# Up products by halves, one engine for the copies of WMID, the first half's down products ahead of the last up products

## The chip, the cores and the metric

One Trainium2 chip, 8 cores. Each core works on one batch element (256 tokens of 128 features) and holds its own copy of all weights; the cores don't talk to each other. The metric is the device time of the slowest core, in microseconds (us), as the median of several executions.

## What is computed

The reference, cut to what matters (x is 8 x 256 x 128, hidden width 512, 16 heads of 8):

```python
def ffn(x):
    h = x @ W_exp + b_exp                  # 128 -> 512
    h = butterfly(h, up_weights)           # 9 stages, each a 2x2 mix of pairs
    h = gelu(h + up_bias)
    h = butterfly(h, down_weights)
    return h @ W_con + b_con + down_bias   # 512 -> 128
def attn(x):                               # causal, softmax in 16 heads
    Q, K, V = x @ WQ + bQ, x @ WK + bK, x @ WV + bV
    return sum over heads of softmax(mask(Q K^T / sqrt(8))) V @ WO, + 16 * bO
x = x + 0.5 * ffn(layernorm(x))
x = x + attn(layernorm(x))
x = x + 0.5 * ffn(layernorm(x))
```

## The kernel before

A butterfly is linear, so the kernel folds both butterflies into the weights once, at its start, and uses the folded weights in both ffn layers. A butterfly's nine stages are split into four fine ones and three coarse ones inside a block of 128, and two between the four blocks (chunks c = 0 to 3).

**The stage that the change touches** runs from the start to about 19 us:
- TensorE does WARMUP warm-up products (a constant against itself, into P[2], read by nobody), then waits for the matrices.
- VectorE expands the tables into E_UP and E_BOTH and builds M_FINE[0] and M_COARSE[0] (128 x 512 each, all four chunks in one instruction); GpSimd builds M_FINE[1] and M_COARSE[1] for the down side, once VectorE has done both of its own (`m_up_ready`, 2).
- TensorE multiplies M_FINE[0] with WEXP (four chunks, "MID", line 861); two chunks share a PSUM bank. ScalarE copies the first bank to WMID (line 458), VectorE the second (line 664). TensorE multiplies M_COARSE[0] with WMID (line 871).
- ScalarE scales (PART, line 463), VectorE adds (UP7, line 677); TensorE does the last up stage with diagonal matrices made by ScalarE (DIAG, line 449), into WUP_BANK (line 889). Ahead of the fourth of these products it transposes both halves (u = 0, 1: 128 tokens each) of the normalised x, XN (line 886). ScalarE copies WUP (two copies) and XNT.
- TensorE makes the product of the two down matrices (line 878), ScalarE copies it to PROD_DOWN (line 486). The down side between the blocks: ScalarE scales WCON (PARTD, line 467), VectorE adds (DN8, line 682), GpSimd scales DN8 (PARTD, line 399, four instructions), VectorE adds (DN7, line 707). TensorE multiplies PROD_DOWN with DN7 ("fold_down", line 920), VectorE copies to WDN times 0.5 (line 712).
- The ffn of layer 0: `up(0, u, k)` (line 901) four chunks per half, Gelu by ScalarE (line 492), `down(0, u, k)` (line 910) four chunks per half, accumulated. VectorE adds the residual (line 719), takes the moments, GpSimd raises the variance to -1/2 (line 369), VectorE normalises (line 615), TensorE does WARM_LN[0] warm-up products meanwhile and then transposes (line 855).

A product in float32 shows in the profile as two TensorE instructions; four chunks are x8.

The order on each engine is written by hand, and every engine takes its instructions in that order. On TensorE: up of half 0, fold_down of both pairs, up of half 1, then

```python
            for u in range(U):
                for k in range(C):
                    down(0, u, k)
```

The chunks of up and Gelu go in the order CHUNKS = [0, 2, 1, 3], those of down in layer 0 in the order 0, 1, 2, 3: `down(0, u, 1)` waits for the third Gelu of its half, `down(0, u, 3)` for the fourth. In layer 0, `up(0, 1, k)` writes the bank that `up(0, 0, k)` wrote and waits for that chunk's Gelu. On ScalarE, BQS and WQS (the scaled query bias and weights, for the attention) come after the second WUP copy and ahead of PROD_DOWN. On VectorE, DN8[0] comes ahead of the two normalised halves of x.

What follows (attention from 19 to 46 us, the second ffn to 52 us, the output) isn't touched.

Of the kernel before, what the change touches and what calls it, by code (L numbers as in the profile page):

```python
# [8 lines left out]
ALU = mybir.AluOpType  # L9
# [4 lines left out]
S, D, H = 256, 128, 16  # L14
# [31 lines left out]
FINE = 4  # L46
# [12 lines left out]
WARMUP = 10  # L59
WARM_LN = (7, 1, 2)  # L60
# [60 lines left out]
def build(nc, x, tables, w_exp, w_con, w_qk, w_v, w_o, cols, rows, out):  # L121
    ctx = ExitStack()
    with ctx:
# [107 lines left out]
        mid_dve = sem("mid_dve")  # L231
# [14 lines left out]
        wdn_ready = sem("wdn_ready")  # L246
# [89 lines left out]
        def _(pool):  # L336
# [49 lines left out]
            pool.wait_ge(m_up_ready, 2)  # L386
# [47 lines left out]
        def _(act):  # L434
# [22 lines left out]
            act.wait_ge(mid_done, 1)  # L457
            act.activation(WMID[:, 0:2, :].rearrange("p c e -> p (c e)"), MID_BANK[0][:, 0:2 * (D + 1)], ACT.Copy).then_inc(mid_act, 1)
            diagonals(DIAGONALS[6:])
# [13 lines left out]

            act.wait_ge(wcon_in, 16)
            for cc in range(2):
                for c8 in range(2):
                    down8(c8, cc)
            copy_wup(0)
            act.wait_ge(xnt_done, U)
            act.activation(XNT[:, :], P[4][:, 0:S], ACT.Copy).then_inc(xnt_ready, U)  # L480
            copy_wup(1)
            act.activation(BQS[:, :], COL[:, COL_BQ:COL_BQ + STACKS], ACT.Copy, scale=SCALE).then_inc(biases_ready, 1)
            act.wait_ge(wqk_in, 16)
            act.activation(WQS[:, :, :], WQK[:, 0:STACKS, :], ACT.Copy, scale=SCALE).then_inc(wqs_ready, 1)
# [10 lines left out]
            for u in range(U):  # L495
                for k in range(C):
                    gelu(0, u, k)
# [90 lines left out]
        def _(dve):  # L588
# [43 lines left out]
            def both_level(n):  # L632
# [4 lines left out]
                if n > 1:  # L637
# [15 lines left out]
            dve.tensor_tensor(M_FINE[0][:, :, :, :],  # L653
                              E_UP[FINE - 2][:, :].rearrange("p (c b) -> p c b", c=C).unsqueeze(2).to_broadcast([128, C, NA, NB]),
                              IN_A[:, :].unsqueeze(1).unsqueeze(3).to_broadcast([128, C, NA, NB]), ALU.mult).then_inc(m_up_ready, 1)
            dve.wait_ge(e_both_ready, COARSE - 1)
            dve.tensor_tensor(M_COARSE[0][:, :, :, :],
                              E_BOTH[COARSE - 2][:, 0:C * NA].rearrange("p (c a) -> p c a", c=C).unsqueeze(3).to_broadcast([128, C, NA, NB]),
                              IN_B[:, :].unsqueeze(1).unsqueeze(1).to_broadcast([128, C, NA, NB]), ALU.mult).then_inc(m_up_ready, 1)
# [26 lines left out]
            for u in range(U):  # L686
                normalise(0, u)
# [152 lines left out]
        def _(pe):  # L840
# [25 lines left out]
            for c in range(C):  # L866
                if c == 0:
                    pe.wait_ge(mid_act, 1)
                elif c == 2:
                    pe.wait_ge(mid_dve, 1)  # L870
# [326 lines left out]
```

## Time and profile before

| | |
|---|---|
| median of 2 runs | 56.05 us (56.01 to 56.1) |
| the profiled execution's own time | 55.74 us |
| its span (first to last instruction, slowest core) | 54.2 us |
| spans of the 8 cores | 53.4 to 54.2 us |
| TensorE busy in the span | 47.9 us (88%) |
| VectorE, ScalarE, GpSimd busy | 33.5, 36.8, 24.9 us |

The time is 1.5 us more than the span: what lies ahead of the first and behind the last instruction. All rows below are of core 3, whose span is 54.2 us, unless another core is named. Times in them count from the start of the core's span. PE is TensorE's products, PEld its weight loads, DVE VectorE, ACT ScalarE, POOL GpSimd.

### The profile page before, as it was taken

What the parts mean: (1) busy time and instruction counts of PE and PEld (TensorE: products, weight loads), DVE (VectorE), ACT (ScalarE), POOL (GpSimd) and SP (SyncE); (2) the same over time, 40 slices, a digit from 0 to 9 for tenths busy, and PEclk for the clock granted to TensorE, in tenths of its full rate; (3) what the DMA queues carried; (4) which work ended last, traced back from release to release, by engine and by line L of the source; (5) the groups of instructions that cost most, each with busy time, mean ns of one, the idle gap of its engine ahead of it and who ended that gap; (6) DMA issues with size and microseconds to landing.
All of it is one profiled execution on the core that took longest, in us unless ns stands there. A gap on an engine that the chain in (4) does not pass through costs nothing.

```text
span 54.2 us, 1456 instructions; the slowest of 8 cores (53.4 to 54.2 us)
## 1 busy us (share of the span) xinstructions
PE 47.9 (88%) x352; PEld 33.7 (62%) x352; DVE 33.5 (62%) x106; ACT 36.8 (68%) x109; POOL 24.9 (46%) x56
## 2 busy tenths in 40 slices
PE   1999487999999979987999999999988998999920
PEld 1331475588998357844667668667874765599910
DVE  0516966997325726799969955994995775622020
ACT  0825779779589229779989769889779737273800
POOL 3796079798890612999999810000000006070000
PEclk9999999999999999999999999999999999999999
DMA  0394994000000000000000000000000000000101
GB/s 0 89 273 111 264 235 161 33 6 0 0 6 18 0 0 0 0 0 0 8 13 12 13 3 12 0 0 0 0 0 18 0 0 0 0 0 6 48 0 48
DMA packets 1720, 1.87 MB, mean 34 GB/s; under 512 B 368, under 2 KB 1200, under 8 KB 1712
## 3 DMA queue, kind: packets, MB, share of 16 engines
q1 hardware_dynamic: 1568, 1.76, 12.1%
q8 instruction: 3, 0.05, 0.4%
q14 instruction: 5, 0.04, 0.3%
q10 hardware_dynamic: 144, 0.02, 0.3%
HBM read 1.58 MB, written 0.13 MB: 32 GB/s over the span
## 4 chain that ended last, share of the span: by engine, by line
PE 68%; DVE 8%; ACT 6%; issue 6%; DMA 6%; DVEq 0%; ACTq 0%
PE P L1013 10%; PE P L910 8%; PE P L992 7%; PE P L901 7%; PE P L1031 7%; DMA TAB<-tables 6%; PE P L844 4%; PE P L889 4%; PE P L989 3%; PE P L920 2%; PE P L1043 2%; PE P L1060 2%; ACT PX L537 2%; PE P L878 2%; PE P L1052 2%
## 5 line engine op out<-in xcount | busy, mean ns | idle before, releaser
L537 ACT ACTIVATE PX<-P,NM 128x128 f32<-128x128 f32 (+1 forms) x32 | 11.3, 421 | 1.6 <-DVE NM L760 1.2
L369 POOL TENSOR_TENSOR RS<-MV,HALF 128x1 f32<-128x1 f32 x4 | 2.2, 558 | 17.1 <-DVE MV L611 17.1
L760 DVE TENSOR_REDUCE NM<-P 128x2 f32<-128x512 f32 (+2 forms) x13 | 8.3, 645 | 2.8 <-PE P L992 2.6
L420 POOL TENSOR_SCALAR KM<-KS,HM 128x128 fp32r<-128x128 f32 (+1 forms) x12 | 8.4, 720 | 2.1 <-DVE KS L732 2.1
L992 PE MATMUL P<-KM,QP 128*128 128x512 f32 (+1 forms) x26 | 9.1, 435 | 0.0
L844 PE MATMUL P<-const-bfloat16-1.0 128*128 128x512 bf16 x23 | 8.0, 487 | 1.1 <-PEq L1157 1.1
L1013 PE MATMUL P<-IDF,PX 128*128 128x128 f32 x48 | 7.5, 276 | 0.6 <-ACT PX L537 0.4
L1013 PEld LDWEIGHTS P<-IDF,PX 128*128 128x128 f32 x48 | 5.5, 140 | 2.9 <-issue 2.1
L492 ACT ACTIVATE HT<-P,BUP 128x128 f32<-128x128 f32 x16 | 4.8, 367 | 2.3 <-PE P L901 2.1
L768 DVE COPY PT<-P 128x512 f32<-128x512 f32 (+1 forms) x9 | 5.5, 615 | 0.5 <-PE P L1013 0.5
L844 PEld LDWEIGHTS P<-const-bfloat16-1.0 128*128 128x128 bf16 x23 | 2.6, 117 | 4.0 <-issue 3.3
L910 PE MATMUL P<-WDN,HT 128*128 128x128 f32 x32 | 4.6, 287 | 0.0
L901 PE MATMUL P<-XNT,WUP 128*128 128x128 f32 x32 | 4.4, 280 | 0.1
L1031 PE MATMUL P<-PT,VS 128*32 128x128 f32 x88 | 4.3, 280 | 0.1
L992 PEld LDWEIGHTS P<-KM,QP 128*128 128x128 f32 x26 | 4.3, 193 | 0.2
L901 PEld LDWEIGHTS P<-XNT,WUP 128*128 128x128 f32 x32 | 3.9, 191 | 0.7 <-issue 0.6
L910 PEld LDWEIGHTS P<-WDN,HT 128*128 128x128 f32 x32 | 4.0, 190 | 0.2
L989 PE MATMUL P<-MSK,IDB 128*128 128x256 bf16 (+2 forms) x13 | 3.9, 302 | 0.1
L449 ACT ACTIVATE DIAG<-IDF,COL 128x128 f32<-128x128 f32 x8 | 2.5, 390 | 1.6 <-DMA COL<-cols 1.6
L545 ACT ACTIVATE PT<-P 128x512 f32<-128x512 f32 x4 | 2.4, 597 | 1.1 <-PE P L1013 0.9
L1031 PEld LDWEIGHTS P<-PT,VS 128*32 128x32 f32 x88 | 2.2, 108 | 1.5 <-issue 1.5
L399 POOL TENSOR_SCALAR PARTD<-DN,COL 128x128 f32<-128x128 f32 x4 | 2.5, 650 | 0.3 <-DVE DN L669 0.3
(115 smaller groups left out, 86.6 us busy)
## 6 DMA issues: line engine op xcount, KB each, us to landing
WEXP<-w_exp SPq DMA_DIRECT2D x1, 258.0 KB, 3.3
WCON<-w_con SPq DMA_DIRECT2D x1, 256.0 KB, 6.5
WQK<-w_qk SPq DMA_DIRECT2D x1, 256.0 KB, 6.7
ROW<-rows SPq DMA_DIRECT2D x1, 256.0 KB, 6.6
TAB<-tables SPq DMA_DIRECT2D x1, 176.0 KB, 3.2
X<-x SPq DMA_DIRECT2D x1, 128.0 KB, 3.8
WO<-w_o SPq DMA_DIRECT2D x1, 128.0 KB, 6.5
KM<-KS SPq DMA_DIRECT2D x8, 8.0 KB
```

Of the source, the lines that this page charges most:

```text
L420: pool.tensor_scalar(KM[:, h, at], KS[:, h // HPS, at], HM[:, h % HPS:h % HPS + 1], None, ALU.mult).then_inc(km_pool, 1)
L492: act.activation(HT[:, c, u * 128:(u + 1) * 128], FFN_UP[n][k][:, 0:128], ACT.Gelu, bias=BUP[:, c:c + 1])\
L537: ins = act.activation(PX[:, i % 2, n * keys:(n + 1) * keys], S_BANK[i % 3][:, n * keys:(n + 1) * keys], ACT.Exp, bias=NM[:, i % 3, n:n + ...
L760: dve.tensor_reduce(NM[:, i % 3, 0:n], S_BANK[i % 3][:, 0:width(i)].rearrange("p (n k) -> p n k", n=n), AX.X, ALU.max, negate=True).then_i ...
L768: dve.tensor_copy(PT[:, i % PT_BUFS, 0:width(i) // 128, :], PT_BANK[i % 2][:, 0:width(i)].rearrange("p (n q) -> p n q", q=128)).then_inc(p ...
L844: pe.matmul(bank[:, :], ONES[:, 0:128], ONES, start=True, stop=True)
L901: pe.matmul(FFN_UP[n][k][:, 0:128], WUP[:, c * 128:(c + 1) * 128], XNT[:, u * 128:(u + 1) * 128], start=True, stop=True).then_inc(up_done, 1)
L910: ins = pe.matmul(FFN_DOWN[n][u][:, 0:D], HT[:, c, u * 128:(u + 1) * 128], WDN[:, c, :], start=k == 0, stop=k == C - 1)
L989: pe.matmul(by_tile[:, 1::2, :] if u else by_tile, IDB[:, :], MSK[:, 0:len(heads), :], start=True, stop=False, skip_group_check=True)
L992: ins = pe.matmul(ps[:, 0:width(i)], QP[:, a, part, u * 128:(u + 1) * 128], KM[:, HPG * g + heads.start:HPG * g + heads.stop, 0:(u + 1) * ...
L1013: ins = pe.transpose(PT_BANK[i % 2][:, n * 128:(n + 1) * 128], PX[:, i % 2, n * 128:(n + 1) * 128], IDF[:, :])
L1031: ins = pe.matmul(OT_BANK[n % 3][quadrant(r), 0:128], VS[:, keys, HPG * g + r, :], PT[:, i % PT_BUFS, (r - heads.start) * (u + 1) + keys, ...
```

## The change

1. WARMUP goes from 10 to 11, WARM_LN[0] from 7 to 5.
2. VectorE builds M_FINE[0] and M_COARSE[0] in two instructions each, chunks 0 and 1, then 2 and 3. TensorE waits for each pair of chunks alone; GpSimd's M_FINE[1] waits for all four instructions.
3. ScalarE copies both banks to WMID; VectorE's copy is gone. The last two diagonals move from between those copies to behind PART.
4. VectorE normalises both halves of x ahead of DN8[0].
5. On ScalarE, the third and fourth scaled WCON move behind the first WUP copy and the XNT copy; BQS and WQS go to VectorE, behind WDN's first pair.
6. WDN's second pair is copied by ScalarE, between the Gelus of half 0 and half 1; its first pair stays on VectorE.
7. TensorE's order behind fold_down: up of half 1, chunks k = 0, 1; down of half 0; up of half 1, k = 2, 3; down of half 1.

```diff
--- before.py
+++ after.py
@@ -56,8 +56,8 @@
 OT_ON_VECTOR = LAST - 2
-WARMUP = 10
-WARM_LN = (7, 1, 2)
+WARMUP = 11
+WARM_LN = (5, 1, 2)
 WARM_END = (1, 2)
@@ -228,7 +228,6 @@
         mid_act = sem("mid_act")
-        mid_dve = sem("mid_dve")
         prod_down_done = sem("prod_down_done")
@@ -243,7 +242,8 @@
         wdn_done = sem("wdn_done")
-        wdn_ready = sem("wdn_ready")
+        wdn_dve = sem("wdn_dve")
+        wdn_act = sem("wdn_act")
         biases_ready = sem("biases_ready")
@@ -383,7 +383,7 @@
             pool.wait_ge(inside_ready, 2)
-            pool.wait_ge(m_up_ready, 2)
+            pool.wait_ge(m_up_ready, 4)
             pool.tensor_tensor(M_FINE[1][:, :, :, :],
@@ -454,9 +454,10 @@
 
-            act.wait_ge(mid_done, 1)
-            act.activation(WMID[:, 0:2, :].rearrange("p c e -> p (c e)"), MID_BANK[0][:, 0:2 * (D + 1)], ACT.Copy).then_inc(mid_act, 1)
-            diagonals(DIAGONALS[6:])
+            for k in range(2):
+                act.wait_ge(mid_done, k + 1)
+                act.activation(WMID[:, 2 * k:2 * k + 2, :].rearrange("p c e -> p (c e)"),
+                               MID_BANK[k][:, 0:2 * (D + 1)], ACT.Copy).then_inc(mid_act, 1)
             for nb in range(2):
@@ -471,17 +472,16 @@
 
+            diagonals(DIAGONALS[6:])
             act.wait_ge(wcon_in, 16)
-            for cc in range(2):
-                for c8 in range(2):
-                    down8(c8, cc)
+            for c8 in range(2):
+                down8(c8, 0)
             copy_wup(0)
...
             act.activation(XNT[:, :], P[4][:, 0:S], ACT.Copy).then_inc(xnt_ready, U)
+            for c8 in range(2):
+                down8(c8, 1)
             copy_wup(1)
-            act.activation(BQS[:, :], COL[:, COL_BQ:COL_BQ + STACKS], ACT.Copy, scale=SCALE).then_inc(biases_ready, 1)
-            act.wait_ge(wqk_in, 16)
-            act.activation(WQS[:, :, :], WQK[:, 0:STACKS, :], ACT.Copy, scale=SCALE).then_inc(wqs_ready, 1)
             act.wait_ge(prod_down_done, 1)
@@ -492,9 +492,12 @@
 
-            for u in range(U):
-                for k in range(C):
-                    gelu(0, u, k)
+            for k in range(C):
+                gelu(0, 0, k)
+            act.wait_ge(wdn_done, 2)
+            act.activation(WDN[:, 2:4, :].rearrange("p c e -> p (c e)"), WDN_BANK[1][:, 0:2 * D], ACT.Copy, scale=0.5).then_inc(wdn_act, 1)
+            for k in range(C):
+                gelu(0, 1, k)
 
@@ -650,18 +653,18 @@
             dve.wait_ge(e_up_ready, FINE - 1)
-            dve.tensor_tensor(M_FINE[0][:, :, :, :],
-                              E_UP[FINE - 2][:, :].rearrange("p (c b) -> p c b", c=C).unsqueeze(2).to_broadcast([128, C, NA, NB]),
-                              IN_A[:, :].unsqueeze(1).unsqueeze(3).to_broadcast([128, C, NA, NB]), ALU.mult).then_inc(m_up_ready, 1)
+            for cs in (slice(0, 2), slice(2, 4)):
+                dve.tensor_tensor(M_FINE[0][:, cs, :, :],
+                                  E_UP[FINE - 2][:, :].rearrange("p (c b) -> p c b", c=C)[:, cs, :].unsqueeze(2).to_broadcast([128, 2, NA, NB]),
+                                  IN_A[:, :].unsqueeze(1).unsqueeze(3).to_broadcast([128, 2, NA, NB]), ALU.mult).then_inc(m_up_ready, 1)
             dve.wait_ge(e_both_ready, COARSE - 1)
-            dve.tensor_tensor(M_COARSE[0][:, :, :, :],
-                              E_BOTH[COARSE - 2][:, 0:C * NA].rearrange("p (c a) -> p c a", c=C).unsqueeze(3).to_broadcast([128, C, NA, NB]),
-                              IN_B[:, :].unsqueeze(1).unsqueeze(1).to_broadcast([128, C, NA, NB]), ALU.mult).then_inc(m_up_ready, 1)
+            for cs in (slice(0, 2), slice(2, 4)):
+                dve.tensor_tensor(M_COARSE[0][:, cs, :, :],
+                                  E_BOTH[COARSE - 2][:, 0:C * NA].rearrange("p (c a) -> p c a", c=C)[:, cs, :].unsqueeze(3).to_broadcast([128, 2, NA, NB]),
+                                  IN_B[:, :].unsqueeze(1).unsqueeze(1).to_broadcast([128, 2, NA, NB]), ALU.mult).then_inc(m_up_ready, 1)
             dve.wait_ge(x_in, 16)
...
                 moments(0, u)
-            dve.wait_ge(mid_done, 2)
-            dve.tensor_copy(WMID[:, 2:4, :].rearrange("p c e -> p (c e)"), MID_BANK[1][:, 0:2 * (D + 1)]).then_inc(mid_dve, 1)
             for u in range(U):
@@ -681,10 +684,10 @@
 
+            for u in range(U):
+                normalise(0, u)
             dve.wait_ge(wcon_in, 16)
             down8(0, 0, 0)
-            for u in range(U):
-                normalise(0, u)
             down8(1, 1, 0)
@@ -707,10 +710,12 @@
 
-            for nb in range(2):
-                dve.wait_ge(wdn_done, nb + 1)
-                dve.tensor_scalar(WDN[:, 2 * nb:2 * nb + 2, :].rearrange("p c e -> p (c e)"),
-                                  WDN_BANK[nb][:, 0:2 * D], 0.5, None, ALU.mult).then_inc(wdn_ready, 1)
+            dve.wait_ge(wdn_done, 1)
+            dve.tensor_scalar(WDN[:, 0:2, :].rearrange("p c e -> p (c e)"), WDN_BANK[0][:, 0:2 * D], 0.5, None, ALU.mult).then_inc(wdn_dve, 1)
+
+            dve.tensor_scalar(BQS[:, :], COL[:, COL_BQ:COL_BQ + STACKS], SCALE, None, ALU.mult).then_inc(biases_ready, 1)
+            dve.wait_ge(wqk_in, 16)
+            dve.tensor_scalar(WQS[:, :, :], WQK[:, 0:STACKS, :], SCALE, None, ALU.mult).then_inc(wqs_ready, 1)
 
@@ -856,18 +861,17 @@
             pe.wait_ge(wexp_in, 16)
-            pe.wait_ge(m_up_ready, 1)
             for c in range(C):
+                if c % 2 == 0:
+                    pe.wait_ge(m_up_ready, c // 2 + 1)
                 ins = pe.matmul(MID_BANK[c // 2][:, c % 2 * (D + 1):(c % 2 + 1) * (D + 1)],
...
                     ins.then_inc(mid_done, 1)
-            pe.wait_ge(m_up_ready, 2)
             for c in range(C):
-                if c == 0:
-                    pe.wait_ge(mid_act, 1)
-                elif c == 2:
-                    pe.wait_ge(mid_dve, 1)
+                if c % 2 == 0:
+                    pe.wait_ge(m_up_ready, c // 2 + 3)
+                    pe.wait_ge(mid_act, c // 2 + 1)
                 pe.matmul(P[c][:, 0:D + 1], M_COARSE[0][:, c, :, :].rearrange("p a b -> p (a b)"), WMID[:, c, :], start=True, stop=True)\
@@ -906,7 +910,7 @@
                 if n == 0 and u == 0 and c % 2 == 0:
-                    pe.wait_ge(wdn_ready, c // 2 + 1)
+                    pe.wait_ge(wdn_act if c else wdn_dve, 1)
                 ins = pe.matmul(FFN_DOWN[n][u][:, 0:D], HT[:, c, u * 128:(u + 1) * 128], WDN[:, c, :],
@@ -928,12 +932,14 @@
                 fold_down(nb)
+            for k in range(C // 2):
+                up(0, 1, k)
             for k in range(C):
+                down(0, 0, k)
+            for k in range(C // 2, C):
                 up(0, 1, k)
-
-            for u in range(U):
-                for k in range(C):
-                    down(0, u, k)
+            for k in range(C):
+                down(0, 1, k)
 
...

```

## Rows read from the trace of the kernel before

**Rows 1.** The page: the granted clock in 40 slices, and two groups (mean ns behind the busy time).
```profile
PEclk9999999999999999999999999999999999999999
...
L492 ACT ACTIVATE HT<-P,BUP 128x128 f32<-128x128 f32 x16 | 4.8, 367 | 2.3 <-PE P L901 2.1
...
L901 PE MATMUL P<-XNT,WUP 128*128 128x128 f32 x32 | 4.4, 280 | 0.1
```

**Rows 2.** The chain that ended last, in order of time: start, us, what.
```profile
5.36 0.70 DVE M_FINE_UP L653
...
6.20 0.70 PE P L861 x4
...
6.98 0.40 ACT WMID L458
...
8.55 0.36 DVE UP L669
...
9.05 1.53 PE P L889 x6
...
10.83 0.30 PE P L886
...
12.62 0.89 PE P L901 x8
...
13.56 1.13 PE P L920 x8
...
15.59 1.79 PE P L910 x16
17.37 1.53 PE P L844 x7
...
18.93 0.31 PE P L855
```

**Rows 3.** Timeline of VectorE: start, us, tile, shapes, count, idle before.
```profile
5.04 0.21 DVE L627 TENSOR_TENSOR E_UP<-TAB,E_UP 128x64 f32<-128x64 f32 x1
...
5.97 0.69 DVE L657 TENSOR_TENSOR M_COARSE_UP<-E_BOTH,IN_B 128x512 f32<-128x512 f32 x1
...
9.60 0.45 DVE L669 SCALAR_TENSOR_TENSOR DN<-WCON,COL,PARTD 128x128 f32<-128x128 f32 x1
9.98 0.70 DVE L615 TENSOR_SCALAR XN<-X,MV,RS 128x128 f32<-128x128 f32 x2
10.60 0.34 DVE L669 SCALAR_TENSOR_TENSOR DN<-WCON,COL,PARTD 128x128 f32<-128x128 f32 x1
...
12.88 0.47 DVE L669 SCALAR_TENSOR_TENSOR DN<-DN,COL,PARTD 128x128 f32<-128x128 f32 x1 [0.20 <-POOL PARTD L399]
14.36 0.87 DVE L712 TENSOR_SCALAR WDN<-P 128x256 f32<-128x256 f32 x2 [1.01 <-PE P L920]
...
17.55 0.29 DVE L719 TENSOR_TENSOR X<-XB,P 128x128 f32<-128x128 f32 x1
```

**Rows 4.** Timeline of ScalarE.
```profile
7.26 0.68 ACT L449 ACTIVATE DIAG<-IDF,COL 128x128 f32<-128x128 f32 x2
...
9.08 1.28 ACT L440 ACTIVATE PARTD<-WCON,COL 128x128 f32<-128x128 f32 x4
...
12.20 0.41 ACT L484 ACTIVATE WQS<-WQK 128x256 f32<-128x256 f32 x1
12.71 0.60 ACT L486 ACTIVATE PROD_DOWN<-P 128x512 f32<-128x512 f32 x1
```

**Rows 5.** Timeline of GpSimd, core 3.
```profile
10.23 2.54 POOL L399 TENSOR_SCALAR PARTD<-DN,COL 128x128 f32<-128x128 f32 x4 [0.33 <-DVE DN L669]
```

**Rows 6.** The same, core 2.
```profile
10.08 2.91 POOL L399 TENSOR_SCALAR PARTD<-DN,COL 128x128 f32<-128x128 f32 x4 [0.33 <-DVE DN L669]
```

**Rows 7.** Four warm-ups, timelines of TensorE from 4.0 to 5.9 us, core 3.
```profile
3.60 1.91 PE L844 MATMUL P<-const-bfloat16-1.0 128*128 128x512 bf16 x4
```

**Rows 8.** The same, core 5.
```profile
3.61 1.11 PE L844 MATMUL P<-const-bfloat16-1.0 128*128 128x512 bf16 x4
```

## The prediction

> **What bounds the kernel now.** Start with the clock line and the chain that ended last. The granted clock is full in every slice [rows 1]; it is not a limit in the shown execution once the warm-ups are over. In the chain, read which engine holds it and where it changes hands [rows 2]. Up to 9.05 us it is a relay: VectorE's M_FINE (5.36 to 6.06), TensorE's MID products (from 6.20, four of eight), ScalarE's WMID copy (from 6.98), and so on to VectorE's first UP7 at 8.55. There every shortened step and every step that starts earlier pays in full. From 9.05 to 17.37 the chain lies almost wholly on TensorE: eight products take 0.89, so one starts every 0.112 us, and the only holes are one ahead of the second transpose at 10.83 (XN's second half ends at 10.68 [rows 3]) and one ahead of fold_down at 13.56. From 17.37 to 18.93 the warm-ups only fill the time of the residual, the moments and the normalisation (VectorE's residual starts at 17.55 [rows 3]); the real chain there is VectorE's and GpSimd's. So the figure to forecast is the end of the last down product, 17.37 us, since what follows hangs on it alone and isn't touched.
>
> **The change, part by part.** Handing over costs, by the rows: VectorE to TensorE 0.14 (6.06 to 6.20), TensorE to ScalarE 0.10 (6.90 to 6.98, taken a little larger since ends are rounded), ScalarE to TensorE 0.14 by analogy with VectorE's, VectorE or ScalarE to VectorE 0.11.
>
> Halves. A tensor_tensor of 512 elements takes 0.69 us, the one of 64 elements 0.21 [rows 2, 3], so 1.07 ns an element and 0.14 fixed; 256 elements come to 0.42. Two instructions of 512 start 0.61 apart (5.36, 5.97 [rows 2, 3]), two of 256 then 0.34. The first half of M_FINE ends at 5.78 and MID starts at 5.92 in place of 6.20; the second half ends at 6.12, before TensorE has done chunks 0 and 1. All four halves end at 6.80 in place of 6.66: 0.14 later for GpSimd's M_FINE[1], whose product isn't wanted before 11. Gain: 0.28.
>
> Warm-ups. The eleventh starts at about 5.31. At the high clock level (2.4 GHz) seven warm-ups take 1.53, 0.22 each [rows 2]; at the low one (1.2 GHz) twice that, 0.43 (four took 1.91 on core 3, with the long modelled end of the last [rows 7], where core 5, already at the high level for some, took 1.11 [rows 8]). Even at the low level the eleventh is over at 5.74, ahead of 5.92. It costs nothing where the tables land as late as on this core. What it may buy or lose is which level MID starts at: in the trace MID at 6.20 ran at the high level (four in 0.70), and 0.28 earlier its first pair may still run at the low one. Bounds: 0 and 0.2; I take 0.05, since only the first pair falls in that stretch. The two warm-ups less behind the last down leave a hole of some 0.6 us ahead of the transpose; the hole between warm-ups and MID in the trace was as long (5.5 to 6.20) and the granted clock stayed full, so nothing.
>
> WMID. ScalarE copies the first bank from 6.70 to 7.09, the second from 7.15 (the second bank's products end at 7.05) to 7.54. TensorE takes chunk 0 at 7.24 and wants chunk 2 at 7.68: no hole. The two diagonals move behind PART; they take 0.68 [rows 4] and end at 9.5, wanted at 10.3. UP7's first instruction starts at 8.28 in place of 8.55, the diagonal products at 8.78 in place of 9.05. VectorE without its copy has mean and variance half a microsecond earlier, so GpSimd's power comes straight behind M_FINE[1], at 8.7; in time.
>
> XN ahead of DN8. Both halves of XN are made from 9.33 to 9.95, in place of to 10.68. TensorE's third diagonal product goes until 10.15, so the transposes run at 10.18 and 10.29 with no hole, where they were at 10.46 and 10.83. That takes away the hole of 0.26. The product of the down matrices starts at 11.03, 0.53 earlier than in the trace (0.28 + 0.26), and ends at 12.08.
>
> What is behind it on ScalarE: PARTD 0 and 1 from 9.39, first WUP copy from 10.41, XNT from 10.70, PARTD 2 and 3 to 11.69 (four take 1.28 [rows 4], 0.29 apart), second WUP copy 11.57 to 11.96. PROD_DOWN, without BQS and WQS ahead of it (WQS 0.41), starts when its product is there, 12.18, in place of 12.71, and ends at 12.78 (0.60 [rows 4]). The four ups of half 0 start at 11.92, with no hole. fold_down started 0.25 behind the end of the copy (13.31 to 13.56 [rows 2, 4]: two waits in a row), so it starts at 13.03, a gain of 0.53. BQS and WQS on VectorE fall behind WDN, about 14.1 to 14.5, where VectorE has nothing until the residual at 15.6; nothing. If that cover were gone they would cost 0.5.
>
> The new danger is DN7. DN8[0] now follows XN: 9.95 to 10.30, in place of 9.60 to 10.05 [rows 3]. GpSimd's four products start 0.18 later than DN8's end, at 10.48 in place of 10.23, and take 2.54 [rows 5]: to 13.02. The last DN7 takes 0.47 [rows 3], 13.12 to 13.59; fold_down's last chunk wants it at 13.78 less 0.14. It fits by 0.05 us. Bounds for the four products: 2.54 on this core and 2.91 on core 2 [rows 5, 6]. They take longer when VectorE is at work beside them. In the new order VectorE waits for PARTD 2 from about 10.6 to 11.5, so the first two run undisturbed; I take 2.54. The Trainium skill (GPSIMD Engine Reference, Specifications) says that GpSimd shares its SBUF interfaces with VectorE, and that they contend when VectorE has two SBUF inputs; a scalar_tensor_tensor of DN8 has two. By that page the two bounds would be the case with and without such a neighbour, and the lower one would hold for the first two products.
>
> The new order of TensorE. fold_down's last chunk starts at 13.78. Then, 0.112 apart: its second product, ups 0 and 1 (4), the downs of half 0 (8), up 2 (2): the second product of up 2 starts at 13.78 + 15 x 0.112 = 15.46 and ends at 15.74 (0.28 [rows 1]). In between, WDN's first pair is ready on VectorE at 14.15 (two take 0.87 [rows 3]), wanted at 14.45; its second pair on ScalarE at 14.67 (0.40, as WMID [rows 2], from 14.27), wanted at 14.89. Neither holds TensorE up. Queued behind this copy on ScalarE are the first two Gelus of half 1; they run 14.56 to 15.2 and are wanted at 15.8 and later. The third Gelu starts at 15.84, takes 0.37 [rows 1], ends at 16.21; down(0, 1, 1), second in the down order, waits for this third Gelu and starts at 16.35. TensorE could have started it at 16.02: a new hole of 0.33, plus 0.08 for the restart. From there six products to the end: 0.19 + 4 x 0.112 + 0.28 = 0.91, so 17.26. The gain of 0.53 has shrunk by 0.41 to 0.12, since the last two ups now stand too near to the downs that need their Gelus. The downs of half 0 end 1.0 us earlier, but normalising half 0 is queued on VectorE behind the moments of half 1, so that buys nothing.
>
> **Sum.** 17.37 - 0.12, plus 0.05 for the clock: 0.07 us gained. The profiled execution took 55.74 us, with 1.5 us around its span; it becomes 55.65 to 55.7. The median of the runs shown, 56.05, is 0.31 above that execution; the predicted median is 55.95.
>
> **Rivals.**
> A, slower: GpSimd's products of DN8 become the bound. If they take 2.91, the last DN7 ends at 13.96, fold_down's last chunk starts at 14.10, and all behind it shifts by 0.32: the last down ends at 17.58, 0.21 later than now, 56.25 to 56.3. It decides from the point where the last DN7 ends after 13.75. For it: half of its price already stands on core 2. Against: VectorE's new idle stretch beside the first two.
> B, faster: the hole ahead of down(0, 1, 1) doesn't appear or is short, because TensorE is late elsewhere or ScalarE early. Without it TensorE's queue bounds the stretch, 0.53 gained: 55.5.
> C: nothing of it reaches the end. 0.1 us is soaked up on a core whose weights land late, or in the attention: 56.05.
> D, slower by much: the granted clock falls. With less work of TensorE ahead of the attention and new holes at 13.0, 16.0 and 18.2, the clock goes to its low level for a stretch. At the low level four warm-ups cost twice as much (0.43 against 0.22 each), and some 3 us of products at it add 1.5 to 3 us: 57.5 to 59. Against: the holes in the trace, up to 0.7, left the clock full. The Trainium skill (TensorE: Matmul & The Clock Gate, HAM oscillation) warns of just such stretches between bursts; the row of the clock shows none so far.
>
> **Chances.** Forecast (55.75 to 56.1) 0.45; A 0.2; B 0.18; C 0.13; D 0.04. Measurement of this kernel can tell about 2% (1.1 us) from no change, and no case but D reaches that: faster 0.03, within 0.92, slower 0.05. The range takes in B and A: 55.4 to 56.35.
>
> **What would show it.** In the new profile: MID starts 0.28 us earlier against M_FINE's start; no hole between the transposes; PROD_DOWN at 12.2; DN7's last at 13.1 to 13.6; a wait of TensorE for HT ahead of the last downs of 0.3 us; the residual of half 1 at 17.4, that of half 0 at 15.7. The forecast is wrong if fold_down waits for DN7, if the hole for the Gelu is missing, or if the clock line shows anything but nines. The start of the tables' arrival differs between executions, so all of these count from M_FINE's start.

## The result and the profile after

The changed kernel takes 56.42 us, median of 22 runs (55.97 to 57.77); its profiled execution took 56.55 us with a span of 55.0. Beside it the kernel before takes 56.58, median of 21 runs on the same chips (55.53 to 57.91). Still the ratio is 1.0101 [1.007, 1.0133], slower by 1%. The ratio leaves out the executions in which a core stands out behind the others, and the kernel before has such a core in more than half of its executions (51 of 81 of those run beside the experiments r, s and t), the changed one in few (3 of 23). The prediction was 55.95, with a range that ended at 56.35.

Two further numbers are used below. The *mean span* is that of all cores over all executions, without those more than 0.75 us above the median of these same spans: 53.89 us before, 54.40 after. And a profiled execution is cut at the residual of half 1: from M_FINE's start to it, on the undisturbed cores (the shortest ones, where nothing but M_FINE holds MID up), and from it to the end, median of the cores. Before: 12.07 and 36.58. After: 12.28 and 36.93. So there are two losses of their own, 0.21 in the edited stretch, where I had forecast a gain of 0.12, and 0.35 in the part behind it, which the change doesn't touch. (The first is the less certain: 12.07 before is that of cores 1 and 4, while core 3, on which the forecast rests, has 12.19; against it the loss is 0.09, and the mean span leaves 0.16 for it.)

The page of the changed kernel, the granted clock in 40 slices:
```profile
PEclk9999999999999999999999999999999999999998
```

The chain that ended last, core 3: start, us, what. It answers to [rows 2].
```profile
1.09 4.85 PE P L849 x11
6.05 1.04 PE P L867 x4
7.17 0.40 ACT WMID L459
...
9.79 0.54 DVE XN L618 x2
10.38 0.36 DVE DN L672
11.50 2.16 POOL PARTD L399 x3
13.75 0.48 DVE DN L672
14.36 0.46 PE P L924 x2
14.82 0.45 PE P L905 x4
15.27 0.89 PE P L914 x8
16.48 0.38 ACT HT L492
16.99 0.92 PE P L914 x6
18.01 0.30 DVE X L724
...
41.23 0.41 issue
```
Three things are new against [rows 2]. The warm-ups are at the head of the chain, and four MID products behind them take 1.04 where they took 0.70. From 9.79 to 14.2 the chain is no longer TensorE's but runs from XN over DN8 and GpSimd's four products to the last DN7: fold_down's last chunk waits for it. And at 16.48 stands the Gelu that the last six down products wait for. The last of them ends at 17.91, 12.54 behind M_FINE's start (5.37), where it was 12.01 before.

The same in TensorE's timeline, core 3: start, us, products, count, idle before.
```profile
6.05 1.47 PE L867 MATMUL P<-WEXP,M_FINE_UP 128*128 128x129 f32 x8
...
10.61 0.38 PE L890 MATMUL P<-IDF,XN 128*128 128x128 f32 x2
...
13.27 0.91 PE L924 MATMUL P<-DN,PROD_DOWN 128*128 128x128 f32 x6
14.36 0.46 PE L924 MATMUL P<-DN,PROD_DOWN 128*128 128x128 f32 x2 [0.19 <-DVE DN L672]
...
16.45 0.39 PE L914 MATMUL P<-WDN,HT 128*128 128x128 f32 x2
16.99 0.91 PE L914 MATMUL P<-WDN,HT 128*128 128x128 f32 x6 [0.16 <-ACT HT L492]
```
The transposes follow each other at once, as forecast; fold_down has a hole for DN7, the downs one for HT.

ScalarE, GpSimd and VectorE of the same core, answering to [rows 3 to 5].
```profile
9.87 0.69 ACT L440 ACTIVATE PARTD<-WCON,COL 128x128 f32<-128x128 f32 x2
...
12.42 0.60 ACT L486 ACTIVATE PROD_DOWN<-P 128x512 f32<-128x512 f32 x1
```
```profile
10.91 2.74 POOL L399 TENSOR_SCALAR PARTD<-DN,COL 128x128 f32<-128x128 f32 x4 [1.11 <-DVE DN L672]
```
```profile
5.37 0.88 DVE L657 TENSOR_TENSOR M_FINE_UP<-E_UP,IN_A 128x256 f32<-128x256 f32 x2
...
13.75 0.47 DVE L672 SCALAR_TENSOR_TENSOR DN<-DN,COL,PARTD 128x128 f32<-128x128 f32 x1 [0.20 <-POOL PARTD L399]
...
41.01 0.17 DVE L782 RECIPROCAL RL<-P 128x4 f32<-128x4 f32 x1
41.65 0.19 DVE L785 TENSOR_TENSOR ZH<-P,RL 128x32 f32<-128x32 f32 x1 [0.47 <-DVE RL L782]
```
The last two rows are the loss behind the edit. In the kernel before, VectorE's same two stood 0.28 apart:
```profile
40.53 0.17 DVE L777 RECIPROCAL RL<-P 128x4 f32<-128x4 f32 x1
40.81 0.19 DVE L780 TENSOR_TENSOR ZH<-P,RL 128x32 f32<-128x32 f32 x1
```
Now they stand 0.64 apart, on every core, and nothing in the profile is late in between: what the product waits for ended 0.41 before it starts (0.05 in the kernel before).

### The profile page after: what moved, and what is told of

It is laid out like the page before. It is cut to its first block, busy times and chain, and to the rows that moved or that the text cites. A ratio compares the mean times of both kernels' runs of the same rounds, so it can differ in the third digit from the quotient of the medians.

```text
span 55.0 us, 1458 instructions; the slowest of 8 cores (53.8 to 55.0 us)
## 1 busy us (share of the span) xinstructions
PE 48.4 (88%) x351; PEld 34.1 (62%) x351; DVE 33.3 (61%) x108; ACT 36.9 (67%) x109; POOL 25.2 (46%) x56
## 4 chain that ended last, share of the span: by engine, by line
PE 62%; DVE 10%; issue 10%; ACT 7%; POOL 4%; DVEq 1%; ACTq 0%; POOLq 0%
PE P L849 10%; PE P L1019 10%; PE P L914 8%; PE P L998 7%; PE P L1037 6%; PE P L905 5%; POOL PARTD L399 4%; PE P L995 3%; PE P L1049 2%; PE P L867 2%; PE P L1066 2%; ACT PX L540 2%; DVE XN L618 2%; DVE DN L672 2%; PE P L1058 2%
```

## The experiments

"Front" is M_FINE's start to the residual of half 1 in the profiled execution, undisturbed cores (in some profiles only one or two of the eight, so it is known to about 0.1); "rest" from there to the end; "behind" counts the core executions over 0.75 us above the median span of that kernel's cores. The row "before" takes in the executions beside r, s and t; with those beside u and v it is 99 of 872, the same 11%.

| kernel | median us | ratio to before | mean span | front | rest | behind |
|---|---|---|---|---|---|---|
| before | 56.6 | | 53.89 | 12.07 | 36.58 | 71 of 648 |
| r1_after | 56.51 | 1.0104 [1.0066, 1.0141] | 54.43 | 12.28 | 36.93 | 2 of 96 |
| r2_old_order | 56.10 | 1.0057 [1.0022, 1.0093] | 54.14 | 11.90-11.97 | 36.95 | 1 of 96 |
| r3_dn8_first | 56.99 | 1.0148 [1.0056, 1.024] | 54.77 | 12.77-12.87 | 36.93 | 1 of 48 |
| r4_both_undone | 56.70 | 1.0131 [1.0054, 1.0209] | 54.61 | 12.3 | 36.92 | 0 of 48 |
| s1_before_w11 | 55.94 | 1.0014 [0.9979, 1.0048] | 53.93 | 12.07 | 36.61 | 0 of 96 |
| s2_after_w10 | 56.27 | 1.0057 [1.0018, 1.0096] | 54.23 | 12.10 | 36.79 | 0 of 96 |
| s3_before_halves | 55.79 | 0.9944 [0.9902, 0.9987] | 53.74 | 12.08 | 36.45 | 4 of 96 |
| s4_before_order | 57.41 | 1.0221 [1.0102, 1.034] | 54.59 | 12.95-13.13 | 36.55 | 7 of 48 |
| t1_halves_w11 | 55.84 | 1.0 [0.9958, 1.0043] | 53.74 | 12.07 | 36.43 | 3 of 96 |
| t2_order_plus_wait | 56.91 | 1.0043 [0.999, 1.0096] | 54.29 | 12.53-12.65 | 36.58 | 8 of 96 |
| t3_xn_first | 56.50 | 0.9973 [0.9889, 1.0058] | 53.59 | 11.82-11.85 | 36.57 | 14 of 96 |
| t4_halves_xn_bqs | 55.32 | 0.9895 [0.9819, 0.997] | 53.34 | 11.70 | 36.42 | 1 of 48 |
| u1_scalar_moves | 56.04 | 1.0048 [1.0016, 1.0079] | 53.88 | 11.85-12.03 | 36.81 | 2 of 48 |
| u2_diagonals_later | 56.21 | 1.0102 [1.0013, 1.019] | 54.01 | 11.90-11.97 | 36.80 | 2 of 48 |
| u3_best_w11 | 55.59 | 0.9969 [0.9942, 0.9997] | 53.52 | 11.81 | 36.44 | 3 of 48 |
| v1_after_dve_wait | 56.01 | 1.0015 [0.9972, 1.0059] | 54.04 | 12.23-12.3 | 36.55 | 2 of 96 |
| v2_before_dve_wait | 57.03 | 1.0149 [1.0058, 1.024] | 54.23 | 12.17-12.29 | 36.94 | 5 of 48 |

The first four take TensorE's order and XN's place back, one by one.

**r1_after**: the changed kernel again.

> The changed kernel once more, beside its variants. Theory 1 (GpSimd's products behind the moved DN8 and the new order of TensorE cost what the front gains): last down product at about 17.9 us, fold_down's last chunk waiting for DN7, a hole for the Gelu of 0.3 us. Theory 2 (the clock level at MID decides): cores where MID runs at the low level are 0.3 to 0.5 us behind cores where it runs at the high level, in both kernels; the two kernels' medians lie within 0.3 us.

Measured: the result above once more. Five cores have a front of 12.28; cores 0, 1 and 4 have 12.8 to 13.18. They differ at MID, TensorE's timelines of core 3 and core 0:
```profile
5.90 1.13 PE L867 MATMUL P<-WEXP,M_FINE_UP 128*128 128x129 f32 x8 [0.82 <-DVE M_FINE_UP L657]
```
```profile
5.77 1.64 PE L867 MATMUL P<-WEXP,M_FINE_UP 128*128 128x129 f32 x8
```
Core 3 is at the high clock level (2.4 GHz), core 0 for part of it at the low one (1.2 GHz). The level is read off the durations; the granted clock that the profile records is 1.00 on core 0 too from 5 to 9 us. Core 0 has no idle time ahead of MID: the warm-ups run into it.

**r2_old_order**:
```
-            for k in range(C // 2): up(0, 1, k)
-            for k in range(C): down(0, 0, k)
-            for k in range(C // 2, C): up(0, 1, k)
-            for k in range(C): down(0, 1, k)
+            for k in range(C): up(0, 1, k)
+            for u in range(U):
+                for k in range(C): down(0, u, k)
```


> The changed kernel with TensorE's old order (all ups of half 1, then all downs). Theory 1: behind fold_down TensorE has no hole, so its last chunk of fold_down to the end of the last down takes 3.1 us in place of 3.5, and the time is 0.4 us lower than the changed kernel's. Rival (the order costs nothing, the clock level at MID makes the difference): time as the changed kernel's within 0.1 us.

Measured: front 0.35 shorter than r1's, mean span 0.29 less. All sixteen downs run without a hole. The rest stays at 36.95, so the order has nothing to do with that loss.

**r3_dn8_first**:
```
+            dve.wait_ge(wcon_in, 16)
+            down8(0, 0, 0)
             for u in range(U):
                 normalise(0, u)
-            dve.wait_ge(wcon_in, 16)
-            down8(0, 0, 0)
```


> The changed kernel with DN8[0] ahead of the normalised halves again. Theory 1: GpSimd's four products start 0.3 us earlier, fold_down's last chunk too, time 0.2 to 0.3 us lower than the changed kernel's, though the transposes wait 0.2 us longer. Rival (the hole ahead of the transposes is worth more): time 0.1 to 0.25 us higher than the changed kernel's.

Measured: front 0.5 longer, mean span 0.34 more. With PARTD made late on ScalarE, VectorE waits for it with XN queued behind, and the transposes wait for XN.

**r4_both_undone**: r2's and r3's edits together.

> The changed kernel with both of these undone: TensorE's old order and DN8[0] first. Theory 1: the two gains mostly add, 0.5 to 0.7 us lower than the changed kernel, so 0.2 to 0.4 us below the kernel before. Rival (clock level): within 0.1 us of the changed kernel.

Measured: front 12.3, 0.4 above r2's. XN's place is worth that much in either order, given ScalarE's new one. With both undone the kernel is still 1.3% slower than before, so the loss lies in the parts that all four share.

The next four do single parts.

**s1_before_w11**: the kernel before with WARMUP = 11, nothing else.

> The kernel before with eleven warm-ups in place of ten, nothing else. Theory 2 (in the kernel before, some cores get the high clock level later than MID because TensorE idles 0.7 us ahead of MID; they end 0.9 us later, and with eight cores one such core sets the time of most executions): such cores become rare, the median falls from about 56.6 to 55.8 to 56.1. Rival (the warm-ups don't matter to that): median as before, within 0.1 us, with the same share of cores near 55.1 us.

Measured: mean span 53.93, as before; but no core stands behind, and the median falls from 56.7 (before, same job) to 55.94. A far-behind core of the kernel before stands 1.1 us above the others (median 55.1).

**s2_after_w10**: the changed kernel with WARMUP = 10 and WARM_LN = (7, 1, 2).

> The changed kernel with ten warm-ups and seven behind the last down, as before. Theory 2: cores 0.8 us or more above the middle of all cores come back, 5 to 12% of them in place of 2%, and the median rises by 0.2 to 0.5 us. Rival: as the changed kernel within 0.1 us.

Measured: no core behind here either; mean span 0.17 to 0.2 lower than with eleven. In the changed kernel the eleventh isn't needed. But 0.13 of this gain lies in the rest, at one TensorE product far behind the edit (see "What stays open" below), so what the eleventh costs by itself is 0.04 to 0.07.

**s3_before_halves**: in the kernel before, M_FINE and M_COARSE in two halves each, MID's products waiting per pair:
```
+            for cs in (slice(0, 2), slice(2, 4)):
+                dve.tensor_tensor(M_FINE[0][:, cs, :, :],
...
+                if c % 2 == 0:
+                    pe.wait_ge(m_up_ready, c // 2 + 1)
```


> The kernel before with M_FINE and M_COARSE by halves, all else as before. Theory 1's front gain: MID starts 0.28 us earlier against M_FINE, and the last down 0.28 us earlier where MID runs at the high level, 0 to 0.1 where it starts at the low level; a middle core 0.1 to 0.2 us shorter. Rival: the halves gain nothing since TensorE's queue from the diagonal products on has slack; 0.

Measured: front 12.08, against 12.07: nothing. The rest is 0.13 shorter, at the same TensorE product as in s2. Cores behind: 4 of 96.

**s4_before_order**: the kernel before with the new order of TensorE (r2's edit reversed).

> The kernel before with the new order of TensorE (ups 0 and 1, downs of half 0, ups 2 and 3, downs of half 1) alone. Theory 1: the last two Gelus come too late for the last downs, a hole of 0.3 to 0.4 us; last down 0.4 us later against M_FINE, a middle core 0.4 us longer. Rival: the order is free, 0.

Measured: front 0.9 to 1.05 longer, over twice the forecast hole. The third Gelu is late by itself (timelines of ScalarE and TensorE, core 3):
```profile
16.44 0.62 ACT L492 ACTIVATE HT<-P,BUP 128x128 f32<-128x128 f32 x2 [1.05 <-PE P L901]
```
```profile
15.65 0.61 PE L901 MATMUL P<-XNT,WUP 128*128 128x128 f32 x4
...
16.95 0.91 PE L910 MATMUL P<-WDN,HT 128*128 128x128 f32 x6 [0.47 <-ACT HT L492]
```
It starts 0.36 after what it waits for. It is ScalarE's 60th recorded instruction.

**t1_halves_w11**: s3 with WARMUP = 11.

> The kernel before with M_FINE and M_COARSE by halves and eleven warm-ups. Theory (the halves and the eleventh warm-up both close the hole of TensorE ahead of MID, and one of them is enough; the eleventh then holds up MID on cores whose tables land early): no cores far behind (0 or 1 of 96), the middle core 0.1 to 0.2 us above the one with halves and ten warm-ups (53.8), the median 55.7 to 55.9. Rival (each adds its own): median under 55.6.

Measured: no better than s3. The halves already take most of the far-behind cores away, and the eleventh warm-up adds nothing.

**t2_order_plus_wait**: s4 with one wait more on ScalarE, at its start, for a semaphore that has long been set, so that every later instruction stands one place further:
```
             act.activation(DUMMY[:, :], HALF[:, 0:1], ACT.Gelu)
+            act.wait_ge(const_ready, 1)
```


> The kernel before with the new order of TensorE, and one more instruction on ScalarE at its start (a wait that is already satisfied). In the run with the order alone ScalarE started its 60th recorded instruction, the third Gelu of half 1, 0.36 us after its wait was over. Theory (the delay sits at a place in ScalarE's instruction stream, not at the data): the delay leaves the third Gelu, and the last down comes 0.3 us earlier. Rival (it belongs to this Gelu's operands or bank): the delay stays, same time.

Measured: front 12.53 to 12.65 in place of 12.95 to 13.13, mean span 0.3 less. The late start is gone:
```profile
15.87 0.62 ACT L493 ACTIVATE HT<-P,BUP 128x128 f32<-128x128 f32 x2 [0.74 <-PE P L902]
```
```profile
15.39 0.61 PE L902 MATMUL P<-XNT,WUP 128*128 128x128 f32 x4
...
16.38 0.91 PE L911 MATMUL P<-WDN,HT 128*128 128x128 f32 x6 [0.16 <-ACT HT L493]
```
Adding a wait that is always met made the kernel faster. What is left against before, 0.46 to 0.58, is the order itself.

**t3_xn_first**: the kernel before with XN ahead of DN8[0] on VectorE (r3's edit reversed).

> The kernel before with both normalised halves of x ahead of DN8[0], nothing else. Theory: the hole ahead of the second transpose goes, the product of the down matrices and fold_down start 0.2 us earlier, and DN7's last fits, since here PARTD comes early; last down 0.2 us earlier, the middle core 0.2 us shorter, the cores far behind stay at 10%. Rival (DN8 late makes fold_down wait for DN7, as in the changed kernel): 0 or slower.

Measured: front 0.23 shorter, mean span 0.3 less, but 14 of 96 cores behind, so the median stays at 56.5. The profiled execution has two of them; the spans, and MID on core 0 and on core 4:
```profile
core 0: 53.2 us, clock 1.000
...
core 2: 55.3 us, clock 1.000
...
core 4: 54.9 us, clock 0.996
```
```profile
5.63 1.13 PE L861 MATMUL P<-WEXP,M_FINE_UP 128*128 128x129 f32 x8 [0.72 <-DVE M_FINE_UP L653]
6.94 1.18 PE L871 MATMUL P<-WMID,M_COARSE_UP 128*128 128x129 f32 x8 [0.18 <-ACT WMID L458]
```
```profile
6.04 2.06 PE L861 MATMUL P<-WEXP,M_FINE_UP 128*128 128x129 f32 x8 [0.52 <-DVE M_FINE_UP L653]
7.89 2.08 PE L871 MATMUL P<-WMID,M_COARSE_UP 128*128 128x129 f32 x8
```
On core 4 all sixteen products take nearly twice the time of core 0's: the low level. Core 2 has 2.06 and 1.91, and the one far-behind core in each of the profiles of s4, t2 and u2 has 2.06 and 2.04 to 2.09 as well. The granted clock that the profile records is 1.00 on core 4 from 5 to 9 us, and the mean of the core hardly differs; only the durations show it.

**t4_halves_xn_bqs**: s3 and t3 together, and BQS and WQS on VectorE behind WDN. Old order, old ScalarE order otherwise, ten warm-ups.

> The kernel before with the three parts that should gain and none of the others: halves, XN ahead of DN8[0], BQS and WQS on VectorE; ten warm-ups, TensorE's old order, VectorE's copy of WMID kept, the diagonals and PARTD where they were. Theory: the gains of the front (0.15 to 0.2), of the transposes (0.2) and of PROD_DOWN (0.1) add up: middle core 53.5, median 55.4 to 55.6. Rival (DN7 becomes the bound and takes the gains beyond the halves): as halves alone, 55.8.

Measured: the fastest of all, 55.32 (six runs), ratio 0.9895 [0.9819, 0.997]; it beats both kernels. Of the 0.55 by which its mean span is shorter, 0.13 to 0.16 lie in the rest, as in s3. TensorE and GpSimd, core 3:
```profile
13.00 1.30 PE L925 MATMUL P<-DN,PROD_DOWN 128*128 128x128 f32 x8
```
```profile
10.57 2.56 POOL L399 TENSOR_SCALAR PARTD<-DN,COL 128x128 f32<-128x128 f32 x4 [0.79 <-DVE DN L668]
```
The front of 11.70 is this core's alone; the others have 11.81 to 13.15. fold_down starts 7.54 behind M_FINE's start, where the undisturbed cores of the kernel before have 8.09: 0.55 gained up to there. It then takes 1.30 in place of 1.13, since its chunks wait for DN7, and gives 0.17 back.

**u1_scalar_moves**: the changed kernel with old order and old warm-ups; beyond t4 it has only ScalarE's moves (WMID whole, diagonals behind PART, PARTD split, half of WDN).

> The changed kernel with TensorE's old order and the old warm-ups (10 and 7). Against the run of halves, XN first and BQS/WQS on VectorE it has only ScalarE's moves: WMID whole, the last diagonals behind PART, the third and fourth PARTD behind WUP and XNT, WDN's second pair. Theory (these moves make DN8[0], and by it GpSimd's products and the last DN7, late): a middle core of 53.9 to 54.0, 0.6 us above that run, with TensorE waiting for DN7. Rival (the moves are free and the order and the warm-ups were all): 53.3 to 53.5.

Measured: front 0.15 to 0.33 longer than t4's, rest 0.39 longer, since VectorE's ZH is late again. GpSimd's four products take 2.72 and fold_down stretches, core 3:
```profile
12.86 1.45 PE L924 MATMUL P<-DN,PROD_DOWN 128*128 128x128 f32 x8
```
```profile
10.41 2.72 POOL L399 TENSOR_SCALAR PARTD<-DN,COL 128x128 f32<-128x128 f32 x4 [0.79 <-DVE DN L672]
```

**u2_diagonals_later**: u1 with the last two diagonals behind the first two PARTD.
```
-            diagonals(DIAGONALS[6:])
             act.wait_ge(wcon_in, 16)
             for c8 in range(2):
                 down8(c8, 0)
+            diagonals(DIAGONALS[6:])
```


> The same with the last two diagonals behind the first two PARTD, in place of ahead of them. Theory: PARTD 0 is ready 0.6 us earlier, DN8[0] then waits for XN alone and starts 0.3 us earlier, the last DN7 and the last down too: middle core 0.2 to 0.3 us shorter. Rival (GpSimd's products take longer then, or the diagonals come too late for the fourth diagonal product): 0 or slower.

Measured: no gain, mean span 54.01 against 53.88. The fourth GpSimd product still takes 0.91. So it isn't the late start of the first two PARTD that makes the price of ScalarE's moves. The third and fourth stay behind the copies of WUP and XNT in this run too, and VectorE still waits for the third, core 0:
```profile
11.70 0.35 DVE L672 SCALAR_TENSOR_TENSOR DN<-WCON,COL,PARTD 128x128 f32<-128x128 f32 x1 [0.85 <-ACT PARTD L440]
```
DN8's second pair is late by that, and three DN7 then follow each other without a pause while GpSimd is at its fourth product; in t4 they come one by one. That the late third and fourth PARTD are the price is likely from these rows, but no run moves them alone.

**u3_best_w11**: t4 with WARMUP = 11.

> Halves, XN first, BQS and WQS on VectorE, as in the run before, with eleven warm-ups. Theory: with the halves the eleventh adds nothing to the middle core (53.3 to 53.5) and makes cores far behind no more frequent than 1 in 50; median 55.3 to 55.5. Rival (the eleventh holds up MID): middle core 0.15 us longer.

Measured: mean span 0.18 more, median 55.59. Ten are enough where the halves are in.

The last two test the rest's 0.35 as t2 tested ScalarE's: VectorE's late product is its 188th recorded instruction, in each variant with that many of VectorE's instructions ahead of it.

**v1_after_dve_wait**: the changed kernel with a second wait for a semaphore already met at VectorE's start.
```
             dve.wait_ge(ident_ready, 1)
+            dve.wait_ge(ident_ready, 1)
```


> The changed kernel with one more instruction at VectorE's start, a second wait that is already satisfied; no work added or moved. In the changed kernel VectorE's 188th recorded instruction, a ZH at about 41 us, starts 0.41 us after what it waits for, in every core and every variant with the same count; in the kernel before that place falls on a wait. Theory (the delay belongs to the place in VectorE's instruction stream): the ZH loses its delay, the time from the last down of layer 0 to the end falls from 37.3 to 36.9 or 37.0 us, a middle core from 54.4 to 54.0. Rival (the delay comes from what runs beside it): no difference.

Measured: rest 36.55 in place of 36.93, mean span 54.04 in place of 54.40, median 56.01. Core 3:
```profile
40.35 0.17 DVE L783 RECIPROCAL RL<-P 128x4 f32<-128x4 f32 x1
40.62 0.19 DVE L786 TENSOR_TENSOR ZH<-P,RL 128x32 f32<-128x32 f32 x1
```

**v2_before_dve_wait**: the same edit in the kernel before.

> The kernel before with the same one wait more on VectorE. Theory: its ZH moves to the 188th place and gets the delay, the time from the last down of layer 0 to the end rises from 37.03 to 37.3 or 37.4 us, a middle core from 53.9 to 54.2 or 54.3. Rival: no difference beyond 0.05 us.

Measured: the loss appears there. Rest 36.94 in place of 36.58, mean span 54.23 in place of 53.89.
```profile
40.70 0.17 DVE L778 RECIPROCAL RL<-P 128x4 f32<-128x4 f32 x1
41.34 0.19 DVE L781 TENSOR_TENSOR ZH<-P,RL 128x32 f32<-128x32 f32 x1 [0.47 <-DVE RL L778]
```

## Why the prediction was wrong

The forecast gave the stretch a gain of 0.12 less 0.05 for the clock. The mean span grew by 0.51. By the steps of the prediction:

**"What follows hangs on it alone and isn't touched": failed, 0.35 us, the largest term.** The change puts one instruction more ahead of that ZH on VectorE (238 recorded in all, in place of 237), so that ZH comes 188th, and it starts 0.41 behind the end of its wait in place of 0.05. One wait more moves the place again and takes the loss away (v1); the same wait brings it into the kernel before (v2). That the loss hangs on the place in the instruction stream and on no data is shown. No view of the kernel before could give its size at this spot, but that of ScalarE had a hint: its third Gelu of half 1 starts 0.13 behind the end of the Gelu ahead of it, where the others start 0.10 to 0.13 before that end.

**"I take 2.54" for GpSimd's four products: failed; rival A came true.** On core 3 of r1, where MID runs at the high level, all from M_FINE's start: fold_down starts at 7.66 (forecast 7.67). That this fits is luck in part, as two misses cancel: MID starts 0.13 later than forecast and the diagonal products 0.12, and from the first diagonal product to the product of the down matrices it takes 2.12, where 2.25 was forecast and the kernel before took 2.51. GpSimd starts at 5.20 (5.12) and takes 2.73, its last chunk of fold_down starts at 8.65 (8.42), the last down ends at 12.19 (11.90). So 0.23 of the miss of 0.29 is DN7, three quarters of the rival's 0.32. The reason against it, VectorE's idle stretch, held for the first two products (0.61 and 0.60) and not for the others (0.68 and 0.91), which run beside the second pair of DN8 and beside three DN7 without a pause. The rule quoted from the Trainium skill (GPSIMD Engine Reference, Specifications), that both engines contend for SBUF interfaces, agrees with these four numbers; but a neighbour isn't enough, since in t4 single DN7 of 0.38 run beside products that take 0.60. The comparison of u1 with t4 shows the price of ScalarE's moves, in the same order and with the same warm-ups: 2.72 against 2.56, 1.45 against 1.30 for fold_down.

**The hole of 0.41 for the Gelu: right.** Taking the order back gives 0.35 (r2 against r1); the order alone costs 0.46 to 0.58 once ScalarE's late start is out of it (t2).

**XN ahead of DN8, gain 0.26: right in the sum** (t3 0.23), and more where PARTD is late (r3, r4). In t3 fold_down starts 0.33 earlier and takes 0.07 longer.

**Halves, gain 0.28: the start moved, by less.** M_FINE's first half takes 0.54, not 0.42, on core 3 of r1, where it starts (5.21) just behind GpSimd's last E_DOWN (5.16 to 5.47); MID starts 0.69 behind M_FINE's start, 0.56 forecast, 0.84 before. On core 3 of v1 and of t4 the first half takes the 0.42 and MID starts at 0.57, as forecast. That GpSimd makes the difference is argued: on core 3 of t4 the two overlap for 0.13 as well. Alone, it isn't worth anything at the residual (s3), since XN behind DN8[0], itself waiting for ScalarE, holds the transposes; the prediction listed that hole but added the two gains. Together with XN and BQS they give 0.37 (t4), not 0.53: up to fold_down's start the gain is the forecast one (0.55), and fold_down's wait for DN7 takes 0.17 of it.

**The clock at MID, "bounds 0 and 0.2; I take 0.05": too low on some cores.** The upper bound was too low: the low level costs four MID products 0.34 on core 3 (1.04 against 0.70), and the cores of r1 with it have a front 0.5 to 0.9 longer than 12.28. On core 0 that is the products' own time. On cores 1 and 4 the tables land earlier, and MID waits for the eleventh warm-up 0.54 and 0.35 longer than on core 3; so "it costs nothing" held only for cores on which the tables land late.

**The other rivals.** B and C didn't happen. D didn't either: the clock line has nines but for an 8 in the last slice; the clock cost what it did in the first 9 us.

**Sum of the parts.** For the front: 12.07, less 0.37 (t4's parts), plus some 0.23 for ScalarE's moves (u1), plus 0.35 for the order, 12.28, as measured. (With ten warm-ups the order costs 0.35 by the mean spans, 54.23 in s2 against 53.88 in u1, but only 0.07 to 0.25 by the fronts of the profiled executions; the parts are known to about 0.1.) These are differences between neighbouring kernels and join end to end, so that they add up is no proof of them. For the rest: 36.58 to 36.93 by VectorE's late instruction. Together 0.56 against 0.51 of the mean span, and the low level at MID on some cores lies in the spread.

**The base.** Where I read 56.05 as the time before, it was the middle of two executions; 71 of 648 core executions of that kernel are 1.1 us late, and a single one among the eight sets the time of the execution. The eleventh warm-up, to which I gave no gain, takes them away in s1 (0 of 96); beside the halves it leaves 3 of 96 and 3 of 48 (t1, u3). So the change gives back the late cores and pays with 0.5 us on all of them, and the medians of all runs, 56.58 and 56.42, hardly differ.

**What stays open.** One is the further 0.13 us of the rest: 36.42 to 36.45 in s3, t1, t4 and u3 against 36.58, and 36.80 against 36.93 in s2, u1 and u2. The traces say where it lies. On all cores, TensorE's first product P<-IDF,PX behind this ZH starts 0.43 to 0.47 behind TensorE's product before it, and in these seven kernels 0.30 to 0.34. TensorE, core 3 of r1 and core 4 of s2:
```profile
41.47 0.30 PE L1070 MATMUL P<-IDF,ZH 128*128 128x128 f32 x1 [0.17 <-DVE ZH L785]
41.94 0.41 PE L1019 MATMUL P<-IDF,PX 128*128 128x128 f32 x2 [0.17 <-DVE PT L773]
```
```profile
41.28 0.30 PE L1070 MATMUL P<-IDF,ZH 128*128 128x128 f32 x1 [0.17 <-DVE ZH L785]
41.62 0.41 PE L1019 MATMUL P<-IDF,PX 128*128 128x128 f32 x2
```
By the edits, the seven have two or three instructions more on TensorE ahead of it than the kernel before (waits and warm-ups), all others none or one more. That fits a delay of the kind that v1 and v2 show for VectorE, on a third engine; no run moves TensorE's stream alone to test it. The other is how ScalarE's moves stretch GpSimd's products (u2).

## What to carry to other kernels

An edit that changes how many instructions stand on an engine can cost 0.35 us far behind it: compare, on each engine, how long after its releaser every small instruction starts, before and after, and try one wait that is always met. Undo the parts singly before judging the whole: here three of them gained 1% and the other parts lost 2%. With eight cores, look at the durations of the first real products on each core; a mean clock of 0.996 to 1.000 hides a core that ran them all at half speed and sets the time of all.

## What the runs showed of the hardware that was not expected

An instruction at a fixed place of an engine's stream can start some 0.2 to 0.4 us late: on VectorE the 188th recorded one (0.41 behind the end of its wait, in every kernel above in which that place falls on ZH), on ScalarE the 60th and the 188th, 128 apart (0.36 behind the end of its wait in s4; in the kernel before 0.25 and 0.23 later than the other Gelus, hidden). Where the place falls on a wait (before, s3, v1) or on a reduction (t4), nothing is lost, and VectorE's 60th isn't late either.

The traces point to the fetching of instructions, though no run tests it. The page counts the packets that carry them, the same in both kernels:
```profile
q14 instruction: 5, 0.04, 0.3%
```
Each has 8192 bytes. One of them starts 0.65 behind the late ZH on core 3 of r1 and of v2, 0.69 behind the late Gelu of s4, 0.66 behind ScalarE's 188th in the kernel before. In v1, where ZH isn't late, one still starts 0.58 behind the 188th instruction, which is there the wait ahead of ZH. On TensorE a packet of 16384 bytes (queue 8) starts 0.65 or more behind the late step that is left open above. As each packet comes after the late instruction, what delays it would be the asking and not the arrival; that is a guess.

A core can run its first sixteen real products at the low level though warm-ups ran until 0.5 us before them (2.06 and 2.08 us against 1.13 and 1.18 in t3), while the granted clock in the profile's record stands at 1.00. One more warm-up (s1), or products that come 0.15 us earlier (s3), brought far-behind cores down from 11% of core executions to 0 and 4%.
